# Attention scores with queries on the partitions, exponentials transposed on TensorE

**Profiler page.** One profiled execution on the slowest core, in us unless ns is written; L12 is line 12 of the kernel. 1 busy time (PEld: TensorE's weight loads), 2 busy tenths in 40 slices (PEclk: granted clock), 3 DMA queues, 4 the chain that ended last, 5 costly groups with the idle time before them and its releaser, 6 DMA issues.

```text
span 360.0 us, 6721 instructions; the slowest of 8 cores (357.1 to 360.0 us)
## 1 busy us (share of the span) xinstructions
PE 312.8 (87%) x1831; PEld 277.9 (77%) x1831; DVE 292.0 (81%) x583; ACT 167.9 (47%) x335; POOL 185.8 (52%) x176
## 2 busy tenths in 40 slices
PE   6568689969999997998999997998599988977965
PEld 6457568968987897966998897996488987756855
DVE  2779888897999899699565599899937989998533
ACT  1153545835655372385343345585515627464100
POOL 1757574763876154399851355076702427993000
PEclk9876989989999999899999999999879999999586
DMA  7931111112110001110122212000000002100000
GB/s 154 245 50 37 31 41 49 31 29 60 31 29 0 3 3 27 34 30 29 32 58 31 29 59 32 3 1 0 1 2 0 3 29 58 33 1 3 13 2 16
DMA packets 10357, 11.87 MB, mean 33 GB/s; under 512 B 1232, under 2 KB 8272, under 8 KB 10320
## 3 DMA queue, kind: packets, MB, share of 16 engines
q1 hardware_dynamic: 10048, 11.17, 13.2%
q10 hardware_dynamic: 272, 0.26, 0.2%
HBM read 11.17 MB, written 0.26 MB: 32 GB/s over the span
## 4 chain that ended last, share of the span: by engine, by line
PE 42%; DVE 28%; issue 17%; ACT 7%; DMA 2%; DVEq 1%; POOL 1%; SPq 0%; ACTq 0%; POOLq 0%
PE score L499 13%; PE product L499 12%; PE shared L499 9%; DVE logits L979 6%; DVE p_lo L861 5%; DVE largest L966 5%; DVE logits L948 3%; PE max_rows L505 3%; DMA logits<-x 2%; DVE head_lo L917 2%; ACT logits L801 2%; ACT p_hi L808 2%; PE shared L585 1%; DVE logits L890 1%; PE product L528 1%
## 5 line engine op out<-in xcount | busy, mean ns | idle before, releaser
L487 POOL TENSOR_TENSOR total<-total,logits 128x512 f32<-128x512 f32 (+7 forms) x88 | 97.6, 1109 | 37.8 <-ACT logits L801 30.4
L499 PE MATMUL product<-p_hi,h_hi 128*128 128x512 f32 (+3 forms) x192 | 68.3, 356 | 6.3 <-DVE p_lo L861 5.7
L499 PE MATMUL score<-u_hi,ht_hi 128*128 128x512 f32 (+3 forms) x192 | 68.0, 354 | 5.0 <-ACT logits L797 4.2
L861 DVE TENSOR_TENSOR p_lo<-logits,p_hi 128x512 fp32r<-128x512 f32 (+1 forms) x72 | 69.1, 961 | 1.6 <-ACT p_hi L808 1.5
L966 DVE TENSOR_TENSOR largest<-logits,largest 128x512 f32<-128x512 f32 (+7 forms) x88 | 59.9, 680 | 8.6 <-ACT logits L797 5.9
L499 PE MATMUL product<-p_lo,h_hi 128*128 128x512 f32 (+3 forms) x192 | 66.6, 347 | 0.0
L499 PE MATMUL product<-p_hi,h_lo 128*128 128x512 f32 (+3 forms) x192 | 66.6, 348 | 0.0
L499 PE MATMUL score<-u_lo,ht_hi 128*128 128x512 f32 (+3 forms) x192 | 66.3, 346 | 0.0
L499 PE MATMUL score<-u_hi,ht_lo 128*128 128x512 f32 (+3 forms) x192 | 66.2, 346 | 0.0
L801 ACT ACTIVATE logits<-logits 128x512 f32<-128x512 f32 (+1 forms) x72 | 43.6, 606 | 41.3 <-DVE logits L979 41.1
L797 ACT ACTIVATE logits<-score 128x512 f32<-128x512 f32 (+1 forms) x72 | 40.2, 568 | 35.7 <-PE score L499 35.2
(11 more groups left out here) (132 smaller groups left out, 541.1 us busy)
## 6 DMA issues: line engine op xcount, KB each, us to landing
logits<-x SPq DMA_DIRECT2D x4, 512.0 KB, 7.6
raw<-w_v SPq DMA_DIRECT2D x8, 256.0 KB, 4.4
raw<-w_o SPq DMA_DIRECT2D x8, 256.0 KB, 2.8
raw<-w_q SPq DMA_DIRECT2D x6, 256.0 KB, 3.1
raw<-w_k_t SPq DMA_DIRECT2D x6, 256.0 KB, 2.8
logits<-w_q SPq DMA_DIRECT2D x2, 256.0 KB, 5.4
logits<-w_k_t SPq DMA_DIRECT2D x2, 256.0 KB, 7.7
y<-x_own SPq DMA_DIRECT2D x1, 256.0 KB, 2.7
```

Source lines behind the costliest of these rows:

```text
L487: pool.tensor_tensor(dst, dst, src, ALU.add).then_inc(total_step, 1)
L499: mm = pe.matmul(dst, lhs[a], rhs[b], start=start and i == 0, stop=stop and i == 2)
L861: return dve.tensor_tensor(dst, src, hi_part.bitcast(F32), ALU.subtract)
```

**Starting point.**

- runs: 365.77, 360.69, 364.19 us; median 364.19
- profiled execution: span of the slowest core (no other time is listed for it): 360.0 us (cores 357.1 to 360.0)
- mean granted TensorE clock, that core: 0.935 of 2.4 GHz
- ScalarE, GpSimd busy: 167.9, 185.8 us
- VectorE: running maximum (88), subtraction (96), masking (64): 59.9, 47.8, 24.2 us
- VectorE: low part of a result from PSUM, 128x512: 684 ns each
- VectorE, low part of the exponentials, all forms (72): 69.1 us
- TensorE: two blocks of 30 warm-up transposes at the end: 5.62 and 5.13 us of the chain that ended last
- chain that ended last: TensorE 42%, VectorE 28%, issue 17%, ScalarE 7%
- last 15 us (345 to 360): TensorE 7.55, VectorE 5.83 us busy, clock 0.81

**Computes.**

```python
h = layernorm(x)                                 # 2048 x 256
q, k, v = h @ w_q + b_q, h @ w_k + b_k, h @ w_v + b_v   # 16 heads of 128
logits = q @ k.T * 128 ** -0.5, minus 1e10 where key > query
x = x + softmax(logits) @ v (all heads) @ w_o + b_o
x = x + dequant(quant(layernorm(x))) @ dequant(quant(w_ffn)).T   # fp8 e4m3, blocks of 128
```

**Change tried.** A block is now 16 own rows x 8 heads, on the 128 partitions; there are 16 such blocks on each of two sides (heads 0 to 7, 8 to 15), and block g needs key tiles 0 to g. `u` is the stationary operand and the rows `h` the moving one, 512 keys at a time. The maximum is a reduction along the columns of PSUM; the exponential is read from PSUM with the negated maximum as bias. TensorE transposes the exponentials, ScalarE and VectorE split them as they leave PSUM, and they are then the stationary operand against `h`, of which the high part has two more columns of ones, so that the sum of a row comes out as column 256. ScalarE scales the result by its inverse, TensorE transposes it back. SCORE_BANKS goes from 3 to 4, SHARED_BANKS from 2 to 3, the result bank from 2 to 1. Two sets of weights are loaded before the first scores, through four buffers; the warm-up transposes before the output projection and before the last product go; the end works on one tile of rows after the other. The order strings are written anew.

```diff
-ALL_FILLS = [(v, f) for v in range(UNITS) for f in range(N_FILLS[v % 2])]
+BLOCKS = [(0, g) for g in range(SLICES)] + [(1, g) for g in reversed(range(SLICES))]
+def tiles_of(b, f):
+    return list(range(f * GROUP, min((f + 1) * GROUP, BLOCKS[b][1] + 1)))
+def fills(b):
+    return (BLOCKS[b][1] + GROUP) // GROUP
...
-PE_ORDER = ("oqqxxuuuuxxSSSSSSSSSSxSxtSxSxSmqSSSVqSVuuVuVtuVmsSSVSrVSVSVSSVVSVSVVSSVtsVVrVmSSSSSSaVaSVsVtrVmVpqVV"
...
+PE_ORDER = ("oqqxuuuuxqquuuuxxSSSxxSxTSTSVSTVxStTSVTtSSVtTSTTtVVSSVVSTTTSVSVSTSttTSVVSSTVTTSVtTTVSVVSTTVStSVTSVVT"
+            "TStSSVTVSVTtTSSSVTVSVTttSSVSTTTSVTTTVVVTTTVVVVtTTVVTVttVqtquaauupuaapqquuuuSSSSSSSTTSTVVVTSSVTSTSVTT"
+            "VTSVSVtSSTTTVSSSSVVVTTTSTVTtSVVTTSTVSSVVtVSVTTStVtVSStTTSSVVTTSVSTTVTSVVTTTSVVtStTVVTTtSVVSTTVVttTSS"
+            "tVTaTVaVttVtptpaawppzfzf")
...
# TensorE: scores
-                need(pe, copied, fill_no(v, f) - SCORE_BANKS + 1)
-                    for c in range(DC):
-                        mm = three(dst, (ht_hi[:, c, keys], ht_lo[:, c, keys]),
-                                   (u_hi[:, c, v % 2, :, first:], u_lo[:, c, v % 2, :, first:]), c == 0, c == DC - 1)
+                need(pe, exp_done, FILL_NO[b, f] - SCORE_BANKS + 1)
+                for c in range(DC):
+                    mm = three(score_bank(b, f), (side_hi[:, c, rows_of(b)], side_lo[:, c, rows_of(b)]),
+                               (ht_hi[:, c, keys], ht_lo[:, c, keys]), c == 0, c == DC - 1)
...
+            def p_transposed(b, f):
+                pe.wait_ge(exp_done, FILL_NO[b, f] + 1)
+                bank = bank_for("T", b, f)
+                for i in range(len(tiles_of(b, f))):
+                    mm = pe.transpose(bank[:, i * P:(i + 1) * P], p_slot(b, f)[:, i * P:(i + 1) * P], ident[:, :])
...
# TensorE: weighted sums
-                        mm = three(unit_cols(product[:, c, :], seg), (h_hi[:, j, width], h_lo[:, j, width]), rhs,
-                                   f == 0, f == last_fill(v) and k == len(segs) - 1)
+                if f == 0 and b > 0:
+                    pe.wait_ge(c_copied, b)
+                split_read("T", b, f)
+                for i, j in enumerate(tiles):
+                    hi, lo = part(pt_hi, b, f)[:, cols], part(pt_lo, b, f)[:, cols]
+                    pe.matmul(product[:, 0:SUMMED], hi, h_hi[:, j, :], start=first, stop=False)
+                    pe.matmul(product[:, 0:DM], hi, h_lo[:, j, :], start=False, stop=False)
+                    mm = pe.matmul(product[:, 0:SUMMED], lo, h_hi[:, j, :], start=False, stop=last)
...
# ScalarE
-                act.activation(logit_cols(v, f), score_bank(v, f)[:, 0:fill_width(v, f)], ACT.Copy).then_inc(copied, 1)
-                act.activation(logit_cols(v, f), logit_cols(v, f), ACT.Exp).then_inc(exp_done, 1)
-                act.activation(part(p_hi, v, f), logit_cols(v, f), ACT.Copy).then_inc(hi_done, 1)
+                act.activation(p_slot(b, f), score_bank(b, f), ACT.Exp, bias=shift[:, b:b + 1]).then_inc(exp_done, 1)
+                act.activation(part(pt_hi, b, f), shared_bank("T", b, f)[:, 0:fill_width(b, f)], ACT.Copy)
+                act.activation(c_rows[:, b % 2, :], product[:, 0:DM], ACT.Copy, scale=row_inverse[:, b:b + 1])
...
# VectorE: maximum (masking, running maximum and subtract_max go)
+                if f == fills(b) - 1:
+                    cols = slice(fill_width(b, f) - P, fill_width(b, f))
+                    dve.tensor_tensor(bank[:, cols], bank[:, cols], mask[:, :], ALU.add).then_inc(masked, 1)
+                if fills(b) == 1:
+                    dve.tensor_reduce(shift[:, b:b + 1], bank, AX.X, ALU.max, negate=True).then_inc(shift_done, 1)
+                else:
+                    dve.tensor_reduce(part_max[:, n:n + 1], bank, AX.X, ALU.max).then_inc(max_done, 1)
...
+                rest(part(pt_lo, b, f), shared_bank("T", b, f)[:, 0:fill_width(b, f)], part(pt_hi, b, f))
+                dve.reciprocal(row_inverse[:, b:b + 1], product[:, DM:DM + 1]).then_inc(inverse_done, 1)
...
# GpSimd
-            def total_(v, f):
...
```

More of the change, by code:

```diff
@@ L36 @@
 HALVES = OWN // P
-STEP = P // CORES
 QUAD = 4
 QUADS = HEADS // QUAD
[L40 to L43, removed]
+SIDES = 2
+SIDE = HEADS // SIDES
+SLICE = P // SIDE
+SLICES = OWN // SLICE
+COLS = 512
+GROUP = COLS // P
 GROUPS = KT // GROUP
+SUMMED = DM + 2
 SCALE = float(P) ** -0.5
@@ L74 @@
[L74 to L99, removed]
@@ L102 @@
-ALL_FILLS = [(v, f) for v in range(UNITS) for f in range(N_FILLS[v % 2])]
+SCORE_BANKS = 4
+SHARED_BANKS = 3
+P_SLOTS = KT * DM // COLS
+PARTS = 4
+RAWS = 4
+BLOCKS = [(0, g) for g in range(SLICES)] + [(1, g) for g in reversed(range(SLICES))]
[3 more added lines that the diff above has]
+    return (BLOCKS[b][1] + GROUP) // GROUP
+ALL_BLOCKS = [(b,) for b in range(len(BLOCKS))]
+ALL_FILLS = [(b, f) for (b,) in ALL_BLOCKS for f in range(fills(b))]
@@ L103 @@
+FILL_NO = {s: k for k, s in enumerate(ALL_FILLS)}
+ALL_GROUPS = [(g, c) for g in range(GROUPS) for c in range(DC)]
 ALL_PAIRS = [(n, p) for n in range(QUADS) for p in range(2)]
[L104 to L107, removed]
+KEYED = [(n, c, p) for n in range(QUADS) for p in range(2) for c in range(DC)]
+ROW_TILES = [(r,) for r in reversed(range(HALVES))]
@@ L200, in attention_ffn @@
         wo_lo = sb("wo_lo", [P, QUAD, DM], F32R)
[L202 to L217, removed]
+        side_hi = sb("side_hi", [P, DC, OWN * SIDE], F32R)
+        side_lo = sb("side_lo", [P, DC, OWN * SIDE], F32R)
+        p_rows = sb("p_rows", [P, P_SLOTS, COLS])
+        pt_hi = sb("pt_hi", [P, PARTS, COLS], F32R)
+        pt_lo = sb("pt_lo", [P, PARTS, COLS], F32R)
+        c_rows = sb("c_rows", [P, 2, DM])
+        heads_hi = [sb(f"heads_hi{i}", [P, QUAD, OWN], F32R) for i in range(2)]
+        heads_lo = [sb(f"heads_lo{i}", [P, QUAD, OWN], F32R) for i in range(2)]
+        part_max = sb("part_max", [P, len(ALL_FILLS)])
+        shift = sb("shift", [P, len(BLOCKS)])
+        row_inverse = sb("row_inverse", [P, len(BLOCKS)])
         y = sb("y", [P, HALVES, DM])
@@ L239, in norm_space @@
[L239 to L246, removed]
+        wf_t_hi = sb("wf_t_hi", [P, DC, DM], F32R)
+        wf_t_lo = sb("wf_t_lo", [P, DC, DM], F32R)
+        norm_tiles = HALVES + KT
+        norms = sb("norms", [P, 13 * (norm_tiles + HALVES)])
+        def norm_space(at, n):
+            out = []
+            for m in (6, 2, 1, 1, 1, 1, 1):
+                cols = norms[:, at:at + n * m]
+                out.append(cols.rearrange("p (n m) -> p n m", n=n) if m > 1 else cols)
+                at += n * m
+            return out
@@ L346, in seg_cols @@
-        def seg_cols(bank, seg):
-            _, _, rows, at, width = seg
-            return bank[:, 0:QUAD * width].rearrange("p (h w) -> p h w", h=QUAD)[:, :, at:at + rows]
-        def unit_cols(rows, seg):
-            _, first, n, _, _ = seg
-            return rows.rearrange("p (h w) -> p h w", h=QUAD)[:, :, first:first + n]
-        def fill_width(v, f):
-            return QUAD * FILLS[v % 2][f][0][4]
-        def logit_cols(v, f):
-            return logits[v % 2][:, f * COLS:f * COLS + fill_width(v, f)]
@@ L362, in score_bank, with pieces, head_pair @@
-        def score_bank(v, f):
-            return score[:, fill_no(v, f) % SCORE_BANKS, :]
-        def part(parts, v, f):
-            return parts[:, fill_no(v, f) % PARTS, 0:fill_width(v, f)]
-        def shared_after(*step):
-            return SHARED_NO[step] + 1
+        def pieces(n, k):
+            if n < 2:
+                return [(2 * k + i, slice(0, OWN), i * OWN) for i in range(2)]
+            return [(e, slice(k * P, (k + 1) * P), e * P) for e in range(QUAD)]
+        def head_pair(p):
+            return [(2 * p + i, slice(0, OWN), i * OWN) for i in range(2)]
@@ new lines, in attended_heads, with fill_width, score_bank, p_slot @@
+        def attended_heads(n):
+            return 0 if n == QUADS - 1 else 1
+        def fill_width(b, f):
+            return P * len(tiles_of(b, f))
+        def score_bank(b, f):
+            return score[:, FILL_NO[b, f] % SCORE_BANKS, 0:fill_width(b, f)]
+        def p_slot(b, f):
+            return p_rows[:, FILL_NO[b, f] % P_SLOTS, 0:fill_width(b, f)]
+        def part(parts, b, f):
+            return parts[:, FILL_NO[b, f] % PARTS, 0:fill_width(b, f)]
+        def rows_of(b):
+            g = BLOCKS[b][1]
+            return slice(g * P, (g + 1) * P)
@@ L372, in norm_rows, with heads_of @@
+        def heads_of(part_, c, heads, rows):
+            return part_[:, c, :].rearrange("p (q h) -> p h q", h=SIDE)[:, heads, rows]
         def norm_rows(k):
@@ L500, in three @@
                 return mm
-            def keep_warm(n):
-                for _ in range(n):
-                    pe.transpose(max_rows[:, 0:P], ident[:, :], ident[:, :])
             def bank_for(*step):
@@ L619, in sums @@
-            def sums(v):
-                pe.wait_ge(total_step, seg_no(v, last_fill(v)) + len(FILLS[v % 2][-1]))
-                bank = bank_for("s", v)
```

(149 more changed lines are left out.)

597 lines of the change are left out of this document (182 added, 415 removed).

**Effect.** The kernel now needs 1.2% more time.

The kernel after takes 367.11 us (median of four runs, 366.56 to 368.11) against 362.68 us before (median of four runs, the three listed above and one more of 361.17): ratio 1.012, 95% interval 1.007 to 1.017. The change makes it a little slower, by some 4 us. The forecast was 342 us.

A forecast was written before the change was run, and what follows sets the result against it. TensorE and VectorE were taken to share the limit, VectorE then no longer setting the pace. TensorE 283 us, clock 11, start waits 16, serial end 20, change of side, small blocks and hand-overs 12: 342 us, between 325 and 361.

The forecast's parts named there:

- 16 us for the start: Start of the kernel after: 16 us of waits, since eight heads' queries come first.
- 12 us for the change of side, the small blocks and the bank hand-overs: Kernel after: one 12 us term in the sum for passing between the two sides, small blocks and bank hand-overs.
- 11 us for the clock: Whole kernel after: 11 us added to TensorE's 283 us for the clock.
- In the blocks TensorE sets the pace, VectorE no longer does, and three transfer banks suffice: Attention, per full group: TensorE needs about 3.2 us, VectorE 1.4, ScalarE 1.2, so three banks suffice.
- VectorE falls from 292 to about 190 us: VectorE's busy time: loses some 223 us, gains some 120 from reductions, low parts from PSUM and small ones; about 190 us.
- TensorE's work comes to 283 us, 17 more than before: TensorE's matmuls and transposes, counted by spacing: about 283 us against about 266 before, the 17 more all on the path.
- The other 94 us of the kernel before are waits, mostly for VectorE, and the clock: Kernel before, beyond TensorE's about 266 of 360.0 us: 94 us of waits, mostly for VectorE, and a clock of 0.935.
- 20 us for the serial end: End of the kernel after: 20 us in the sum for its serial work.
- The other side named in the prediction: Small blocks and single result bank: TensorE stalls about 1 us in 32 blocks, low-clock end; 375 us; slower 0.08.

**Why the prediction was wrong.**

The prediction was 342 us, faster; measured were 367.1 us, 1.2% slower than before. The main cause: the time that the change won in the attention blocks, about 28 us, was given back, 23 us of it in one new place, the change from the first eight heads to the second eight, where TensorE follows a serial chain of value, output, query and keyed-query steps with no block to work on. With the same matmuls in an order that puts those steps among the blocks (and with stand-in data for them, read without the stride) the kernel took 351.64 us, ratio 0.9665 to the kernel before, in place of 1.012. That one stage is enough to decide the sign.

"Lost" below is the time of a stage less its matmuls at their full-clock spacing, an estimate from the timelines of both kernels. By it the forecast's sum missed in two terms: 16 us for the start, where 33 were lost, and 12 us for the change of side, the small blocks and the bank hand-overs, where 31 were. Against these stand 11 us for the clock, which the measured figures hold already, and 4 us too much for the end; TensorE's own work came out 3 us larger.

Point by point:

- *In the blocks TensorE sets the pace, VectorE no longer does, and three transfer banks suffice.* Right. TensorE idled 1.7 of 225 us there. Doubling the transposes of the exponentials (272 more) made the kernel 28 us slower, 0.10 us each, all paid. But the margin is thin: with 192 of them left out, 19 us of work, cores 4 to 7 gained about 12 us (the slowest core, at a lower clock, 9), and TensorE idled 4 us in the first side's blocks in place of 0.7.
- *VectorE falls from 292 to about 190 us.* Nearly right, 201 us. Most of what was missed are the 16 low parts of the keyed queries, 1121 ns each: with the layout without a stride they take 686 ns and VectorE is busy 192 us.
- *TensorE's work comes to 283 us, 17 more than before.* The new sum was nearly right (286), the old one too low: 278, not 266. It counted the narrow pieces at the diagonal by their columns, where matmuls of 64, 128 and 192 columns all cost 0.11 us. So the added work was 8 us.
- *The other 94 us of the kernel before are waits, mostly for VectorE, and the clock.* This is the step that failed first. Of about 82 us lost, 28 lay in the first 60 us and 19 behind the last weighted sum, where VectorE's attention load is not the matter; 35 lay in the blocks. When the kernel before subtracted the maximum on one row per head only, VectorE's busy time fell by 21 us and the spans of cores 4 to 7 by 11 to 12.
- *16 us of waits at the start.* Measured 33, clock included. The kernel before already lost 28 there. Queries of eight heads ahead of the first scores move those from 30.3 to 45.1 us. This term was about half of what came.
- *12 us for the change of side, the small blocks and the bank hand-overs.* Measured 23 for the change of side and 8 for the rest. The prediction put this term down without working it out. It left out that 48 matmuls read the keyed-query and result buffer with a stride of 8 elements and take 0.22 us instead of 0.12, that the splits into it take 1.16 and 1.12 us instead of 0.59 and 0.69, and that the first block of the second side is the largest and stalls on its own maximum. With the stride gone and everything else in place the kernel took 355.38 us, ratio 0.978: 12 us less, about 9 of them at the change of side and 3 in the start, and this too is enough to turn the sign.
- *11 us for the clock.* About 4 us of it can be had back: with 100 idle transposes put into the waits of the start and the change of side the kernel took 362.22 us, and the gain lies at the change of side.
- *20 us for the serial end.* Somewhat too much: 16, against 19 in the kernel before.

The other side named in the prediction, 375 us by a stall in each of 32 blocks, did not come about: the blocks lose 8 us in all. The kernel came out slower by another way, which the prediction had in its sum but not as a rival.

The gains of the runs are not to be added: leaving out the stride and spreading the steps both work on the change of side. By the count of lost time it loses 23 us as it stands, 14 without the stride, and 5 with the steps spread, which takes the stride out of them too. So about 9 us are the stride's and about 9 the order's; the order was not changed by itself. Nor would real data allow all of the spread, as the value steps need the results of all the first side's blocks. The start was not experimented on by itself, beyond the stride and the clock.

**What to carry to other kernels.**

When a change makes one engine the only limit, list the stretches in which that engine has nothing independent to do, and size each from the chain of waits; a busy share averaged over the span hides them. Before idle time is booked as an offloaded engine's gain, split it by stage: here the start lost 28 us before and 33 after, the end 19 and 16. A layout that is good for one reader (here heads side by side for the stationary operand) is to be costed for every other reader and writer of the tile.

**What the runs showed of the hardware.**

- A matmul whose fp32r moving operand is read with a stride of 8 elements (32 bytes) starts every 0.218 us at 256 columns, against 0.120 contiguous, both at a granted clock of 1.00. ScalarE's and VectorE's writes of 128x512 with that stride take 1160 and 1121 ns, against 594 and 686. The Trainium skill, SBUF — State Buffer, in the note on cachelines, says that SBUF reads at full bandwidth only if consecutive accesses stay in the same 16-byte line, so that four fp32 elements is the farthest free stride. The trace agrees in that eight is not free; no run here tries four.
- After a wait of 2.2 us TensorE's 256-column matmuls ran 0.213 us apart for 3.5 us at a granted clock of 0.52, the 1.2 GHz level, then 0.12 at 1.00. In the kernel before, 30 transposes with no other matmul among them began at a granted clock of 0.50 at 339.2 us, and the matmuls right behind them, from 345.0 us, ran at 1.00. Idle transposes of the identity in the waits brought the granted clock of 170 to 230 us from 0.89 to 1.00. The Trainium skill, TensorE: Matmul & The Clock Gate, Part 4, says that the full clock does not engage for transpose mode. Here the measurement differs, and it decides: full clock followed on transposes alone, and 100 of them in the waits gave 4 us.
- A 128x128 fp32 transpose in a row of others costs 0.10 us of TensorE's time: 272 more of them made the kernel 28 us slower.
- In the kernel before, matmuls of 64, 128 and 192 columns all start 0.11 us apart, 320 columns 0.15 and 512 columns 0.23.
